# Attention tiles of 2,048 keys: other pieces for the exponentials and for the row maxima

## The edit

Of the seven positions in the ring, the exponentials of positions 0 to 3 now take one bank and then three (before: two and two); positions 4 (three and one), 5 (two and two) and 6 (one and three) stay. The maxima take units 0 and 1, then 2 and 3; at position 4 three and one, at position 6 one and three. Before, they were three instructions, the last always over unit 3 alone. The custom instruction reads two maxima instead of three.

```diff
--- before.py
+++ after.py
@@ -436,8 +436,8 @@
         attn = sb("attn", [P, DC, P], FP32)
         attnT = sb("attnT", [P, DC, P], FP32)
         rsum = sb("rsum", [P, H, HD], FP32)
-        least = sb("least", [P, 2, 3], FP32)
-        moved = sb("moved", [P, 3], FP32)
+        least = sb("least", [P, 2, 2], FP32)
+        moved = sb("moved", [P, 2], FP32)
         bias = sb("bias", [P, PBUF], FP32)
         halves = sb("halves", [P, 2, H, 2], FP32)
         total = sb("total", [P, H], FP32)
@@ -476,11 +476,11 @@
 
         def first_exp(T):
 
+            return {4: 3, 5: 2}.get(4 * T % RING, 1)
+
+        def first_least(T):
+
             return {4: 3, 6: 1}.get(4 * T % RING, 2)
-
-        def first_least(T):
-
-            return 2 if 4 * T % RING == 5 else 1
 
         def scored(T, u):
 
@@ -720,19 +720,16 @@
                     wait(dve, s_bias, T - 1)
                     nc.vector.tensor_reduce(least[:, T % 2, 0:1], banks(T, 0, n), axis=AX_X, op=ALU.max,
                                             negate=True).then_inc(s_least, 1)
-                    dve.wait_ge(s_scores, scored(T, 2))
-                    nc.vector.tensor_reduce(least[:, T % 2, 1:2], banks(T, n, 3 - n), axis=AX_X, op=ALU.max,
+
+                def shift(T):
+
+                    t, h, n = T // H, T % H, first_least(T)
+                    dve.wait_ge(s_scores, scored(T, 3))
+                    nc.vector.tensor_reduce(least[:, T % 2, 1:2], banks(T, n, 4 - n), axis=AX_X, op=ALU.max,
                                             negate=True).then_inc(s_least, 1)
-
-                def shift(T):
-
-                    t, h = T // H, T % H
-                    dve.wait_ge(s_scores, scored(T, 3))
-                    nc.vector.tensor_reduce(least[:, T % 2, 2:3], banks(T, 3, 1), axis=AX_X, op=ALU.max,
-                                            negate=True).then_inc(s_least, 1)
-                    dve.wait_ge(s_least, 3 * T + 3)
+                    dve.wait_ge(s_least, 2 * T + 2)
                     wait(dve, s_exp, 2 * (T - PBUF) + 2)
-                    nc.vector.tensor_tensor_reduce(moved[:, :], least[:, T % 2, :], stats[:, t, 2, h:h + 1].broadcast_to([P, 3]),
+                    nc.vector.tensor_tensor_reduce(moved[:, :], least[:, T % 2, :], stats[:, t, 2, h:h + 1].broadcast_to([P, 2]),
                                                    stats[:, t, 0, h:h + 1], 3.0e38, ALU.add, ALU.min,
                                                    bias[:, T % PBUF:T % PBUF + 1]).then_inc(s_bias, 1)
```

## The computation

```python
q = _fq_sym(q * scale, axis=-1); k = _fq_sym(k, axis=-1); v = _fq_sym(v, axis=2)
attn = jnp.einsum('bhqd,bhkd->bhqk', q, k)
attn = jax.nn.softmax(attn.astype(jnp.float32), axis=-1)
attn = _fq_unsigned(attn, axis=-1)          # scale = row maximum / 255
out = jnp.einsum('bhqk,bhkd->bhqd', attn, v)
...
x = x + out @ Wp + bp
x = x + ffn(layernorm(x))                   # gelu(y @ wg[0]) * (y @ wg[1]) @ w_linear, in fp8
```

## The kernel as it stood

| | before |
|---|---|
| median of 3 runs | 1,356.87 us (1,356.59 to 1,371.6) |
| profiled execution, own time | 1,363.51 us |
| span of the profile | 1,361.7 us |
| PE busy | 1,076.6 us, 79% |
| DVE busy | 1,100.4 us, 81% |
| ACT busy | 877.1 us, 64% |
| POOL busy | 552.6 us, 41% |
| mean granted TensorE clock | 0.706 of full speed |
| L735 first and last start | 241.4 and 1,134.6 us |

### Profiler output for the unedited kernel

The page is one execution under the profiler, slowest core; times in us unless marked ns, Lnnn a source line. Parts: engine busy times, 40 slices in busy tenths (PEclk is TensorE's granted clock), DMA queues, the critical chain, the costliest instruction groups (busy, mean ns, idle before and its releaser), DMA issues. The chain is left out here.

```text
span 1361.7 us, 20359 instructions
## 1 busy us (share of the span) xinstructions
PE 1076.6 (79%) x6971; PEld 442.3 (32%) x6988; DVE 1100.4 (81%) x2017; ACT 877.1 (64%) x1493; POOL 552.6 (41%) x393
## 2 busy tenths in 40 slices
PE   4999992777787778877877768788777875499997
PEld 2444441123332233332322323233233332244443
DVE  2888887888988988889898898888988883567766
ACT  0222220787777777777777767677777773588886
POOL 0000000554845649456484582746558455000000
PEclk9999996557566565655656656565675655699999
DMA  4433321899998999999999999999999995800001
GB/s 162 93 93 91 87 54 36 183 186 191 181 190 166 181 174 184 188 180 181 178 174 187 185 173 169 166 183 187 172 193 178 176 194 101 315 1 32 32 1 62
DMA packets 593423, 199.43 MB, mean 146 GB/s; under 512 B 569264, under 2 KB 575408, under 8 KB 593328
## 3 DMA queue, kind: packets, MB, share of 16 engines
q1 hardware_dynamic: 584432, 172.27, 68.2%
q0 software_dynamic: 7936, 23.08, 6.1%
q10 hardware_dynamic: 960, 2.88, 0.6%
HBM read 40.89 MB, written 14.68 MB: 41 GB/s over the span
## 5 line engine op out<-in xcount | busy, mean ns | idle before, releaser
L785 ACT ACTIVATE prob<-scores,bias,stats 128x1024 uint16<-128x1024 f32 (+2 forms) x512 | 611.8, 1199 | 221.7 <-DVE bias L735 219.7
L622 PE MATMUL scores<-k3T,q3T 96*128 96x512 bf16 x1024 | 469.0, 570 | 197.6 <-ACT prob L785 191.7
L724 DVE TENSOR_REDUCE least<-scores 128x1 f32<-128x1024 f32 (+1 forms) x256 | 291.4, 1138 | 6.8 <-PE scores L622 3.9
L731 DVE TENSOR_REDUCE least<-scores 128x1 f32<-128x512 f32 x256 | 176.4, 689 | 91.6 <-PE scores L622 89.4
L622 PEld LDWEIGHTS scores<-k3T,q3T 96*128 96x128 bf16 x1024 | 83.1, 113 | 478.9 <-ACT prob L785 433.1
L721 DVE TENSOR_REDUCE least<-scores 128x1 f32<-128x512 f32 (+1 forms) x256 | 193.9, 757 | 9.6 <-PE scores L622 8.4
L582 PE MATMUL misc<-probT,vint 128*32 128x128 f16 x4096 | 131.9, 309 | 7.0 <-DMA probT<-prob 6.2
L582 PEld LDWEIGHTS misc<-probT,vint 128*32 128x32 f16 x4096 | 98.4, 138 | 108.1 <-issue 97.6
L539 POOL TENSOR_SCALAR w_sig<-w_in 128x768 f32<-128x768 f32 x32 | 88.9, 2778 | 106.1 <-DMA x_scratch<-x 60.8
L735 DVE CUSTOM_DVE_ANT_0 moved<-least,stats 128x3 f32<-128x3 f32 x256 | 114.5, 447 | 9.0
L785 ACT ACTIVATION_READ_ACCUMULATOR prob<-scores,bias,stats 128x1 f32 x512 | 99.5, 194 | 0.0
(11 more groups left out here) (110 smaller groups left out, 1335.2 us busy)
## 6 DMA issues: line engine op xcount, KB each, us to landing
w_in<-in_L_ffn_w_gating_dram POOLq DMA_DIRECT2D x32, 256.0 KB, 5.7
ctx_in<-in_ctx_dram SPq DMA_DIRECT2D x16, 256.0 KB, 2.7
x_in<-in_x_dram SPq DMA_DIRECT2D x16, 256.0 KB, 2.9
xres<-in_x_dram SPq DMA_DIRECT2D x16, 256.0 KB, 3.6
w_in<-in_L_ffn_w_linear_dram POOLq DMA_DIRECT2D x32, 128.0 KB, 5.8
probT<-prob SPq DMA_TRANSPOSE x256, 4.6
wg_scratch<-w_out POOLq DMA_DIRECT2D x32, 128.0 KB, 2.3
x_scratch<-x POOLq DMA_DIRECT2D x16, 256.0 KB, 4.4
```

Source lines behind the costliest of these rows:

```text
L622: nc.tensor.matmul(banks(T, u, 1), q3T[0:PARTS * HD, h, :], k3T[0:PARTS * HD, h, u * BANK:(u + 1) * BANK], start=True, stop=True).then_inc ...
L724: nc.vector.tensor_reduce(least[:, T % 2, 1:2], banks(T, n, 3 - n), axis=AX_X, op=ALU.max, negate=True).then_inc(s_least, 1)
L731: nc.vector.tensor_reduce(least[:, T % 2, 2:3], banks(T, 3, 1), axis=AX_X, op=ALU.max, negate=True).then_inc(s_least, 1)
L785: nc.scalar.activation(prob[:, T % PBUF, u * BANK:(u + n) * BANK], banks(T, u, n), ACT.Exp, bias=bias[:, T % PBUF:T % PBUF + 1], scale=sta ...
```

## Forecast, written ahead of the run

A loop between engines was taken to bound the attention stage. A loss of 0.29 us per tile, less half the 0.16 us saved in the maxima, gave 0.21 x 256 = 54 us, so 1,411 us, range 1,362 to 1,455.

## Measured

The kernel now needs 6.0% more time.

| | before | after |
|---|---|---|
| median | 1,358.73 us (4 runs) | 1,443.52 us (4 runs, 1,441.03 to 1,445.7) |
| ratio to before | | 1.0603, interval 1.0533 to 1.0672 |
| span of the profile | 1,361.7 us | 1,443.9 us |
| ACT, first to last of the 256 first exponentials | 241.66 to 1,134.83 us | 242.01 to 1,218.0 us |
| mean period of a tile (that stretch / 255) | 3.503 us | 3.827 us |

The kernel became 84.8 us slower by the medians. The attention stage holds all of it: 0.325 us per tile x 255 = 82.8 us, against 82.2 us between the two spans.

A forecast was written before the change was run, and what follows sets the result against it.

The forecast's parts named there:

- a loop bounds the stage, and not one engine: Attention stage, 256 tiles: ScalarE's exponentials wait for VectorE's bias, VectorE's last maximum for TensorE's last scores.
- the last maximum costs 0.53 us more in five of seven tiles: VectorE behind the last scores: 1.22 us over two banks for 0.69 over one; more over three, nothing over one.
- the first exponential, shorter by 0.42 us, offsets most of that: ScalarE frees bank 0 earlier in four of seven tiles; where nothing else holds TensorE, the loop grows only 0.1 us.
- a displaced score ahead of the job: On TensorE, bank 1's score moves behind the second exponential, ahead of PV or projection work; last scores about 0.4 us later.
- a tile with a displaced score and a job: Attention stage: such a tile pays 0.53 + 0.4 us over a loop of two tiles, about 0.47 us each.
- the rest 0.15 on average: Attention stage: tiles outside the 0.45 share were to lose 0.15 us each on average.
- VectorE's saved busy time: The maxima's busy time falls by 0.16 us per tile; as such instructions partly overlap, half was counted, 0.08 us.
- The share of such tiles, 0.45: Share of tiles at 0.47 us, from jobs behind 13 of 16 tiles and new exponentials in four of seven.

## Afterwards

### Why the prediction was right, and which term it mis-sized

The prediction was 1,411 us with a range of 1,362 to 1,455, and slower by over 2% with a chance of 0.73. Measured were 1,443.5 us, a ratio of 1.0603: the direction and the range held, the sum was too small, 54 us for 84.8. The range was 93 us wide, so that it held says little of the sizes.

**The main cause.** The change makes the row maximum that stands behind a tile's last scores longer: two banks (1.22 us) at five of seven ring positions and three (1.76 us) at one, where one bank (0.69 us) stood. The loop of last scores, last maximum, bias and next exponential sets the period, which grew from 3.50 to 3.83 us. With the maxima alone changed the kernel took 1,454.9 us, 94 us more than before. With three maxima kept and only the last made two banks long, so the same instruction count and VectorE busy time (1,101 us for 1,100), it took 1,442.7 us, 82.5 us more. Two maxima with the short one last wherever the ring allows took 1,415.1 us; the loss left there came mostly from the positions where the last maximum still takes two or three banks (+0.35 and +1.17 us per tile; -0.09 to +0.16 at the others).

**That a loop bounds the stage, and not one engine.** Right. VectorE's busy time fell by 17 us and its waits for scores rose by 100 us; the difference is the 83 us that the span grew.

**That the last maximum costs 0.53 us more in five of seven tiles, and more in the one that takes three banks.** Right in mechanism. With the maxima alone changed, the period behind three-bank maxima rose by 1.03 us of the 1.07 that the instruction grew, and behind two-bank ones by 0.27 to 0.40 of 0.53. Where TensorE has a job between the two tiles (13 of 16) it was 0.44 us behind two-bank ones; behind the tiles without a job the period fell by 0.14 us instead. In the kernel before 89 of the 256 last maxima waited less than 0.15 us for scores, which may be where the rest was absorbed; that wasn't isolated. The Trainium skill says in "Perfetto Trace Analysis", section "Optimizing Scalar/DVE Operations", that grouping into larger operations can improve throughput if the engine is saturated, and that where Scalar or Vector aren't saturated but cause bubbles on other engines, breaking up instructions may let work complete sooner. The traces agree with the second: ScalarE's wait for the bias rose from 219.7 to 301.7 us when the pieces were merged.

**That the first exponential, shorter by 0.42 us, offsets most of that where nothing else holds TensorE.** Right where it was said to hold, and lost elsewhere. A score is displaced when its bank now comes free only with the second exponential instead of the first. At the three ring positions without one, the new exponentials took 0.20 us off the period in the kernel before, and 0.38 us beside the new maxima; two-bank tiles there ended at -0.06 and -0.22 us, where the prediction had +0.1. At the four positions with one they added 0.20 us in either case. So the exponentials alone gave no gain but a small loss, 1,368.4 against 1,360.7 us, and VectorE's waits before its three maxima only moved: 107.3 us in place of 108.0, from the last one (91.6 to 65.3) to the first two (16.4 to 42.0). Beside the new maxima they gave back 11 us by the medians, which the intervals of the two ratios don't separate from none.

**That a displaced score ahead of the job puts the last scores off by about 0.4 us.** Seen, at some positions: for tiles with a job, the median time from the end of the first exponential to the next tile's last maximum grew from 0.79 to 1.25 us behind position 5, whose exponentials did not change. Behind position 0 it grew from 0.79 to 1.18, but there the first exponential became shorter by 0.42 us, so the last scores only failed to come earlier. Behind position 4 it stayed at 0.79, where the first exponential is 1.63 us long and ends last anyway, and behind position 6, where the exponentials did not change either, it grew from 1.27 to 1.65 with the new exponentials alone but fell to 0.98 with the whole change. The price of the displacement by itself was not measured: moving the job ahead of those scores, meant to take it away, cost 36 us more in the changed kernel and 96 us in the kernel before, because the job then delayed the first maximum. With displacement and earlier release together, the exponentials alone cost 7.7 us.

**That a tile with a displaced score and a job pays 0.53 + 0.4 over a loop of two tiles, about 0.47 us, and the rest 0.15 on average, less 0.08 in each for VectorE's saved busy time.** This is the mis-sized term. After the deduction it stood at 0.39 us for such a tile; measured was 0.59. The others stood at 0.07 and measured 0.11. The share of such tiles, 0.45, was right, and the two differences make 0.11 us per tile, about all that the sum was short of. These figures are means of one trace each. The 0.53 was halved with the 0.4, but a last maximum stands in every tile's own loop: with the maxima alone changed, two-bank tiles with a job grew by 0.44 us, and the mean period by 0.37 us (3.503 to 3.875), more than the 0.21 us that the whole sum came to (54 us over 256 tiles). The deduction can't be judged apart: with two maxima and the short one last, four of the five positions where the last maximum stayed one bank long gained 0.06 to 0.09 us, about what it says, and the fifth lost 0.16.

### What to carry to other kernels

Where two engines wait for each other in turn, count only what runs after the last operand arrives: keep that piece short, and put the long pieces where their inputs come early, even at the price of one more instruction. Fewer instructions on an engine that the page shows busy 81% of the time can cost 6%. When a piece is made shorter so that a buffer comes free earlier, list what then comes free later, and look for the wait to move instead of vanish: here a gain of up to 0.4 us per tile at three ring positions was nearly used up by 0.2 us at the four others.

### What the runs showed of the hardware

Maxima over PSUM took 689, 1,223 and 1,756 ns for one, two and three banks of 512 floats: 0.53 us per bank and 0.15 us on top. Going from three maxima to two took 0.145 us per tile off the sum of their lengths (757 + 1,138 + 689 ns against 1,219 + 1,220), but only 17.2 us off VectorE's busy time over 256 tiles, 0.07 us each: in the records neighbouring maxima and bias instructions overlap, by 30.2 us in all before and 11.6 us after.

The small custom instruction that makes the bias (two SBUF inputs) took less than 0.25 us in 183 of 256 tiles of the kernel before, over 1 us in 33 and at most 3.14 (4.06 in the kernel after); its mean did not change with the kernel (447 and 450 ns), so it is no part of the loss. One of them in the run with three maxima, the last over two banks, from VectorE's timeline and then from GpSimd's:

```profile
610.79 3.15 DVE L740 CUSTOM_DVE_ANT_0 moved<-least,stats 128x3 f32<-128x3 f32 x1
```

```profile
610.66 1.48 POOL L519 COPY qrep<-qint 128x1536 bf16<-128x1536 bf16 x1
612.07 0.61 POOL L525 COPY rsum<-rtotal 128x512 f32<-128x512 f32 x1
612.64 1.26 POOL L527 TENSOR_TENSOR xres<-xres,bp 128x512 f32<-128x512 f32 x1
```

GpSimd's three instructions follow one another from 610.66 to 613.90, and the custom instruction, begun at 610.79, ends at 613.94. So it lasted through all three, where most such instructions take 0.22 us. The Trainium skill says in "SBUF — State Buffer", section "Who interferes with whom", that VectorE and GpSimd share a port pair as an exclusive lock. The trace agrees with such a lock; that the stall outlasts a single instruction of GpSimd I had not expected. No run here took GpSimd's work away, so the cause of the stall wasn't tried.
